# Masked attention on one core: two transposes back to back, then two scores back to back

## What was changed

In each group the scores of u+5 are issued behind the transposes of u+1 instead of ahead of them. The wait for `attn_ready` stays with the transposes of u+1, which now come directly behind those of u. Nothing else is moved; the work is the same.

```diff
@@ -534,10 +534,10 @@
 
                     wait_for(pe, block_taken, U * b + u)
                     transposes(b, u)
-                    score_ahead(u + AHEAD)
 
                     wait_for(pe, attn_ready, GROUPS * b + n - 1)
                     transposes(b, u + 1)
+                    score_ahead(u + AHEAD)
                     score_ahead(u + AHEAD + 1)
 
                     wait_for(pe, block_taken, U * b + u + 1)
```

## The computation

```
h = maximum(layernorm(x), 0)
q, k, v = h @ Wq + bq, h @ Wk + bk, h @ Wv + bv          # split into 8 heads of 32
scores = q . k / sqrt(32) + (1 - adj) * -1e9              # 1024 x 1024 for each head
attn = softmax(scores)
x + (attn . v) @ Wo + bo
```

## Baseline

| what | before |
|---|---|
| median of the runs, us | 1089.78 |
| the profiled execution's own time, us | 1088.25 |
| its span, us | 1086.3 |
| granted TensorE clock, mean | 0.993 |
| PE busy, us (share of the span) | 1057.0 (97%) |
| DVE busy, us (share) | 952.4 (88%) |
| POOL busy, us (share) | 919.0 (85%) |
| ACT busy, us (share) | 872.5 (80%) |
| chain that ended last: PE, DVE, ACT | 93%, 3%, 1% |
| DVE mask (L672) waited for PE scores (L459), us in total | 24.5 |
| PE weight load of transposes (L475) waited for DVE attn_t (L681), us in total | 0.3 |

### Profiler output for the unedited kernel

How to read it: one execution, slowest core, us unless ns; L and a number is a source line. 1 busy time by engine, 2 the same in 40 slices (tenths; PEclk the granted TensorE clock), 3 DMA queues, 4 the chain that set the end, 5 groups by cost and what they waited for, 6 DMA issues and landing times.

```text
span 1086.3 us, 51438 instructions
## 1 busy us (share of the span) xinstructions
PE 1057.0 (97%) x22188; PEld 902.5 (83%) x22188; DVE 952.4 (88%) x1727; ACT 872.5 (80%) x1157; POOL 919.0 (85%) x1032
## 2 busy tenths in 40 slices
PE   5799999999999999999999999999999999999997
PEld 3578888888888888888888888888888888888876
DVE  5798988999889998999988998899998999888884
ACT  2688888888788788887888788788888888788894
POOL 2699988989889888988888898888979889888795
PEclk9899999999999999999999999999999999999999
DMA  8641523515125251343324343332523505225101
GB/s 237 200 99 43 138 51 100 138 29 153 58 73 138 51 129 61 91 110 85 95 69 106 85 101 79 108 89 64 134 55 100 126 26 128 60 62 148 39 14 52
DMA packets 70367, 101.10 MB, mean 93 GB/s; under 512 B 10496, under 2 KB 36352, under 8 KB 70144
## 3 DMA queue, kind: packets, MB, share of 16 engines
q1 hardware_dynamic: 70144, 97.82, 34.4%
HBM read 22.28 MB, written 8.39 MB: 28 GB/s over the span
## 4 chain that ended last, share of the span: by engine, by line
PE 93%; DVE 3%; SPq 1%; issue 1%; ACT 1%; DMA 0%; DVEq 0%; ACTq 0%
PE work L475 26%; PE scores L459 22%; PE work L501 20%; PE work L380 10%; PE work L407 5%; PE work L391 5%; PE work L487 4%; SPq L241 1%; DVE ring L672 1%; PE scores L423 1%; ACT probs_t L781 0%; DVE sum_inv L678 0%; PE work L351 0%; PE work L490 0%; DVE stats L589 0%
## 5 line engine op out<-in xcount | busy, mean ns | idle before, releaser
L672 DVE CUSTOM_DVE_ANT_0 ring<-scores,mask 128x1024 f32<-128x1024 f32 x512 | 604.9, 1218 | 28.4 <-PE scores L459 24.5
L779 ACT COPY probs_t<-work 128x1024 f32<-128x1024 f32 x288 | 291.0, 1010 | 156.7 <-PE work L475 154.2
L475 PEld LDWEIGHTS work<-ident,ring 64*128 64x128 f32 x8192 | 308.8, 139 | 105.1 <-issue 24.8
L475 PE MATMUL work<-ident,ring 64*128 64x64 f32 x8192 | 351.2, 225 | 6.3 <-ACT probs_t L781 5.2
L459 PE MATMUL scores<-k,q 64*128 64x512 f32 x2048 | 344.7, 433 | 9.3 <-DMA k<-ring 7.8
L769 ACT ACTIVATE ring<-ring,rowmin 128x1024 f32<-128x1024 f32 x288 | 331.1, 1149 | 15.0 <-DVE rowmin L672 15.0
L828 POOL TENSOR_SCALAR ring<-ring,rowmin 128x1024 f32<-128x1024 f32 x224 | 254.8, 1137 | 95.0 <-DVE rowmin L672 92.4
L836 POOL TENSOR_TENSOR pair_sum<-probs_t 128x512 f32<-128x512 f32 x224 | 288.5, 1288 | 11.2 <-ACT probs_t L781 11.2
L501 PE MATMUL work<-probs_t,v 128*32 128x128 f32 x8192 | 246.9, 273 | 0.0
L781 ACT ACTIVATE probs_t<-work 128x1024 f32<-128x1024 f32 x224 | 229.6, 1025 | 18.6 <-PE work L475 15.6
L501 PEld LDWEIGHTS work<-probs_t,v 128*32 128x32 f32 x8192 | 226.3, 110 | 0.0
(11 more groups left out here) (51 smaller groups left out, 724.9 us busy)
## 6 DMA issues: line engine op xcount, KB each, us to landing
q<-split SPq DMA_DIRECT2D x248, 128.0 KB, 2.7
k<-split SPq DMA_DIRECT2D x240, 128.0 KB, 2.8
xh<-in_x_dram SPq DMA_DIRECT2D x32, 256.0 KB, 4.2
res<-in_x_dram SPq DMA_DIRECT2D x32, 256.0 KB, 3.2
out_dram<-res SPq DMA_DIRECT2D x32, 256.0 KB, 2.6
mask<-in_adj_dram SPq DMA_DIRECT2D x8, 512.0 KB, 6.8
k<-ring SPq DMA_DIRECT2D x16, 128.0 KB, 2.9
q<-ring SPq DMA_DIRECT2D x8, 128.0 KB, 2.8
```

The costliest lines, as they stand in the source:

```text
L475: mm = pe.transpose(banks[:, r, t * QP:(t + 1) * QP], ring[rows, u % RING, t * P:(t + 1) * P], ident[rows, rows])
L672: dve.tensor_tensor_reduce(ring[:, slot, :], scores[u % 2][:, :], mask[:, half * QT + qt, :], 1.0, 3.4e38, ALU.add, ALU.min, rowmin[:, slo ...
L779: act.copy(dst, work[WORK_OF[j]][:, :, :]).then_inc(block_taken, 1)
```

## A guess before measuring

It took TensorE to bound the kernel, busy 97% of the span. Idle time of 0.21 us and 0.06 us of restart gave about 0.27 us a group, 35 us in all, 36 with x: 1126 us, range 1108 to 1138.

## On the chip

The kernel now needs 3.4% more time.

The kernel after takes 1126.28 us (median of five runs, 1125.19 to 1127.27) against 1089.38 us before (1088.61 to 1090.57): the ratio is 1.0337, 95% interval 1.0325 to 1.0349. It is 36.9 us slower. The profiled execution has a span of 1124.3 us at a granted clock of 0.994, against 1086.3 us at 0.993, so the clock has no part in it.

A forecast was written before the change was run, and what follows sets the result against it.

The forecast's parts named there:

- The direction: Whole kernel: slower given 91%, same 5%, faster 4%.
- the first mechanism: Second transposes in each group: without the score as cover, TensorE idles 0.21 us for VectorE's scaling out of work[1].
- VectorE cannot catch up: Projection, masks, reciprocal and scaling in each group: all tied to TensorE's own place, so the stall recurs.
- the wait is longer around transposes of x: Groups where VectorE has more between: the stall should be longer, raising the total from 35 to 36 us.
- Idle time and restart: Second transposes in each group: 0.21 us idle plus 0.06 us for a cold start, about 0.27 us.
- the pair of scores: Two scores in each group: 0.55 us each as before; running them back to back may save a few hundredths.
- the later score of u+5 only delays VectorE's first mask: VectorE's first mask: delayed by about half a microsecond, into idle time it has before the projection.

## Afterwards

### Why the prediction's total was right and one of its steps wrong

It said 1126 us, and 1126.28 was measured. The direction and the first mechanism held; one step was wrong and one term was mis-sized, and the total came out so close because the two errors were of similar size and of opposite sign. That is luck.

The main cause is the exposed wait. Before, the score of unit u+5 stood between the transposes of units u and u+1 and covered the time in which VectorE scales the attention product out of `work[1]`, which the second transposes need. Now TensorE stands still for it. Predicted was an idle time of 0.21 us in each group; the trace after has the second transposes 0.74 us behind the first where 0.52 would do, 0.22 us. With the reciprocal ahead of the scaling replaced by a multiplication (0.29 us for 0.95), the new order took 1103.63 us: 22.7 of the 36.9 us are this wait. The same edit in the order before gave 1088.03 us against 1089.06, within the noise of the runs, so it is the wait and not VectorE's load. The 22.7 us are what the wait costs at the least: with the shorter scaling the second transposes still started 0.05 us behind its end in 121 of 128 groups, and the two took 1.08 us, where in the second group of the execution, which has no attention product to wait for, they took 0.99.

That VectorE cannot catch up held: the wait came 118 times, all through the span, and in the two groups looked at the scaling ended 0.68 us behind the first transposes' start in both, where before it was 0.67 (607.56 against 606.89). That the wait is longer around transposes of x held too, for which the prediction added about 1 us: in 21 of those 28 groups the second transposes start 0.80 to 0.82 us behind the first, for 0.73, some 1.7 us in all.

Idle time and restart were put at 0.27 us a group together, which was right: the two transposes took 1.26 us to the next start (626.78 to 628.04), where they had taken 0.98. The mis-sized term is the pair of scores. It was to save a few hundredths, counted as nothing, and saved 0.09 (1.01 for 1.10 us). So an ordinary group lost 0.19 us, not 0.27, and for the 92 of them that have a projection the sum was some 7 us too large.

The step that failed was that the later score of u+5 only delays VectorE's first mask "into idle time it has before the projection". That is true in the 92 ordinary groups with a projection, in nearly all of which VectorE still idles 0.23 to 0.30 us before it takes the projection out. It is false in the 28 groups that transpose x, the normalised input, because there TensorE itself needs that mask early: x is transposed into the banks of the scores of u+5. Before, that wait was met with 0.07 to 0.09 us to spare in 21 of them and 0.21 to 0.22 in the others; after, the loads wait 13.6 us for it in all, 28 times, 0.5 us each. These groups lost 0.65 us each, 18.4 in all, where the prediction's sum has 28 * 0.27 = 7.6 and about 1 us more, so here it was some 10 us too small. With the old order put back in those 28 groups alone, which takes both waits from them, the kernel took 1108.22 us, 18.1 us less. Putting it back when the scaling was already short brought 12.2 us (1103.63 to 1091.48): that is the late mask's part with what follows from it, about a third of the loss.

Taken in this order the parts are 22.7 us for the scaling, 12.2 us for the late mask where x is transposed, and 2.4 us that are left with both edits, which the trace puts in five groups with neither a projection nor transposes of x. They add up because each is taken from what the one before left. In the other order, the 28 groups first, it is 18.1 us and then 16.7 for the scaling (1108.22 to 1091.48), since those groups had both waits.

### What to carry to other kernels

Where an engine takes its work in the order of the program, as TensorE does here, a piece of work with no pending wait that stands ahead of one with a wait is cover, even if it looks like a needless switch between kinds. Before moving it, read for each wait behind it when it was met, and not only whether it cost anything: here two waits that cost 0.3 and 0 us before had less slack than the 0.5 us that the move took away. And follow the moved piece as well as the gap that it leaves: its consumer may be needed early in some groups only, so look at one group of each kind. A list of waits counts idle time alone, and a wait that ends while earlier loads still run is not in it: the 0.7 us that it showed with the shorter scaling hid about 0.09 us a group (1.08 against 0.99).

The Trainium skill, in "Perfetto Trace Analysis" § Optimization Strategy, says that a gap that recurs in the same way can mean that there are too few buffers. The 118 stalls here fit that, as one pair of banks takes both the attention product and the second transposes; no run gave them banks of their own.

### What the runs showed of the hardware

Two scores back to back, 8 matmuls, took 1.01 us to the next start, where two groups of 4 between transposes took 1.10. Two sets of transposes back to back, 32, took 0.99 us in the execution's second group, in which they had no scaling to wait for, and two sets of 16 apart took 0.98. By that one group, transposes in a row neither gain nor lose, and what the 1.08 us of the ordinary groups with the shorter scaling and the 1.26 after the change have beyond it is the wait.

When VectorE released TensorE, the first weight load started about 0.06 us behind the end of VectorE's instruction (612.20 to 612.26 before, 627.46 to 627.52 after). In the trace before, where a score stands ahead of the second transposes, their weight loads start 0.23 us ahead of their matmuls, while the score's matmuls are still running (607.73 against 607.96).

On 128 x 128 values VectorE's reciprocal took 0.95 us and a multiplication 0.29.
